# Three of the first loads of a LoRA feed-forward kernel issued from ScalarE's queue

**Trace summary.** How to read it: one execution, slowest core, us unless ns; L and a number is a source line. 1 busy time by engine, 2 the same in 40 slices (tenths; PEclk the granted TensorE clock), 3 DMA queues, 4 the chain that set the end, 5 groups by cost and what they waited for, 6 DMA issues and landing times.

```text
span 227.8 us, 2480 instructions
## 1 busy us (share of the span) xinstructions
PE 206.0 (90%) x1088; PEld 74.7 (33%) x1088; DVE 84.9 (37%) x106; ACT 24.8 (11%) x62; POOL 3.0 (1%) x12
## 2 busy tenths in 40 slices
PE   7499999999999999999999999999999998988600
PEld 3155556444334333323233232322322212213100
DVE  2000001000000100128759486694856915836900
ACT  2000011000001000123021130201312100210000
POOL 0000040000000000000000000000000000000000
PEclk9769999999999999999999999999999769999555
DMA  6999999999999999999999999999999999999995
GB/s 249 426 428 428 430 447 452 426 403 460 437 397 429 466 391 434 463 391 457 403 426 434 417 434 427 426 434 426 426 443 413 429 440 426 432 426 429 437 426 227
DMA packets 5914, 95.65 MB, mean 420 GB/s; under 512 B 656, under 2 KB 656, under 8 KB 656
## 3 DMA queue, kind: packets, MB, share of 16 engines
q1 hardware_dynamic: 3600, 61.95, 63.9%
q10 hardware_dynamic: 2304, 33.56, 34.5%
HBM read 61.95 MB, written 33.55 MB: 419 GB/s over the span
## 4 chain that ended last, share of the span: by engine, by line
PE 65%; DMA 20%; DVE 9%; ACT 1%; issue 0%; SPq 0%
PE y_ps L222 25%; PE bx_ps L261 9%; DMA out_y<-xs 9%; PE y_ps L307 9%; PE m_ps L292 9%; DVE xs L467 8%; DMA xs<-in_x 7%; PE y_ps L214 7%; DMA xs<-in_w_gq 4%; PE m_ps L283 2%; PE y_ps L215 2%; PE bx_ps L268 1%; PE y_ps L243 1%; ACT m_sb L417 1%; PE y_ps L234 0%
## 5 line engine op out<-in xcount | busy, mean ns | idle before, releaser
L467 DVE TENSOR_TENSOR xs<-y_ps,xs 128x1024 f32<-128x1024 f32 x64 | 75.0, 1219 | 37.5 <-PE y_ps L307 37.3
L222 PE MATMUL y_ps<-xs,head_sb 128*128 128x512 f32 x128 | 57.5, 598 | 0.0
L307 PE MATMUL y_ps<-xr,m_sb 16*128 16x512 f32 x256 | 45.5, 665 | 2.4 <-ACT m_sb L417 1.4
L222 PEld LDWEIGHTS y_ps<-xs,head_sb 128*128 128x128 f32 x128 | 23.5, 190 | 30.9 <-issue 30.9
L261 PE MATMUL bx_ps<-xs,b_sb 128*32 128x512 f32 x256 | 31.9, 598 | 0.5 <-DMA xs<-in_x 0.5
L292 PE MATMUL m_ps<-up_sb,g_scaled 128*16 128x512 f32 x256 | 31.6, 627 | 0.2 <-DVE g_scaled L457 0.2
L307 PEld LDWEIGHTS y_ps<-xr,m_sb 16*128 16x128 f32 x256 | 14.7, 188 | 27.5 <-DVE xs L467 13.5
L214 PE MATMUL y_ps<-xs,head_sb 128*128 128x512 f32 x32 | 19.2, 685 | 3.2 <-DMA xs<-in_w_gq 3.2
L447 DVE TENSOR_REDUCE neg_max<-m_ps 128x1 f32<-128x8 f32 x8 | 1.3, 159 | 40.5 <-PE m_ps L274 40.5
L292 PEld LDWEIGHTS m_ps<-up_sb,g_scaled 128*16 128x16 f32 x256 | 7.3, 101 | 23.6 <-issue 22.4
L261 PEld LDWEIGHTS bx_ps<-xs,b_sb 128*32 128x32 f32 x256 | 6.7, 109 | 22.4 <-issue 21.0
(11 more groups left out here) (34 smaller groups left out, 41.6 us busy)
## 6 DMA issues: line engine op xcount, KB each, us to landing
out_y<-xs ACTq DMA_DIRECT2D x16, 2048.0 KB, 19.7
xs<-in_x SPq DMA_DIRECT2D x4, 4096.0 KB, 23.2
xs<-in_x SPq DMA_DIRECT2D x8, 2048.0 KB, 17.1
xs<-in_w_main SPq DMA_DIRECT2D x4, 2048.0 KB, 25.3
xs<-in_w_main SPq DMA_DIRECT2D x2, 4096.0 KB, 18.5
xs<-in_w_gq SPq DMA_DIRECT2D x4, 1280.0 KB, 12.0
up_sb<-in_up SPq DMA_DIRECT2D x1, 4096.0 KB, 28.6
head_sb<-in_head SPq DMA_DIRECT2D x1, 1104.5 KB, 5.3
```

Source lines behind the costliest of these rows:

```text
L222: mm = nc.tensor.matmul(y_ps[:, j * S:(j + 1) * S], a_sb[:, n, :], w_ring[:, at, j * S:(j + 1) * S], start=(n == 0), stop=(n == C - 1))
L307: mm = nc.tensor.matmul(y_ps[:, bank * S:(bank + 1) * S], m_sb[rows, b % 2, i * P:(i + 1) * P], xr[rows, b % 2, :], start=True, stop=True)
L467: nc.vector.tensor_tensor(at, y_ps[:, pair:pair + 2 * S], at, ALU.add).then_inc(y_added, 1)
```

**Timings so far.**

| what | value |
| --- | --- |
| time, median of 3 runs | 229.69 us (229.26 to 229.75) |
| the profiled execution's own time | 229.6 us |
| its span in the profile | 227.8 us |
| PE (TensorE) busy | 206.0 us, 90% |
| DVE (VectorE) busy | 84.9 us, 37% |
| ACT (ScalarE) busy | 24.8 us, 11% |
| moved | 95.65 MB: 61.95 MB read, 33.55 MB written |
| queue of loads (q1), of stores (q10) | 63.9%, 34.5% of 16 DMA engines' span |
| mean granted TensorE clock | 0.931 |

**Task.**

```python
# x: 8 x 512 x 2048, ids: 8 adapter numbers, all float32
B_sel = B[ids]; A_sel = A[ids]                       # rank 16
Bx  = einsum('bni,bri->bnr', x, B_sel)
h   = einsum('bnr,bor->bno', Bx, A_sel)              # the input of the feed-forward part
base = einsum('bsi,oi->bso', h, W_org)               # W_org: 2048 x 2048
q = einsum('bi,ki->bk', h.mean(axis=1), Wq)
coeffs = softmax(einsum('bk,ek->be', q, keys) / sqrt(128))
hd = einsum('bsi,eir->bser', h, lora_down)           # 8 experts of rank 64
delta = einsum('be,bser,ero->bso', coeffs, hd, lora_up)
return x + base + delta
```

**Modification.** Whole samples 0 and 1 of x, and `up`, are issued from ScalarE's queue instead of SyncE's. On ScalarE, x 0 waits for the tenth gq chunk, as w 2 does on SyncE; `up` follows ScalarE's scaling of `ka`; x 1 follows `x_rows(0)` and the picking of b_tab's rows. SyncE's order of the other loads stays.

```diff
@@ SyncE
             load_w(2)
-            load_whole_x(0)
             load_w(3)
             load_w(4)
-            load_up()
             load_w(5)
-            sp.wait_ge(b_picked, NB)
-            load_whole_x(1)
             sp.wait_ge(w_used, 10)
             load_x(4, 0)
@@ ScalarE
+            def load_first_x(b):
+                act.dma_start(chunks(b, 0, C), x[b, :, :, :].rearrange("p c t -> p (c t)")).then_inc(x_whole[b], 16)
+
+            def load_up():
+                act.dma_start(up_sb[:, :, :].rearrange("p k m -> p (k m)"),
+                              up[:, :, :].rearrange("p k m -> p (k m)")).then_inc(up_in, 16)
...
+            act.wait_ge(gq_used, 10)
+            load_first_x(0)
             act.wait_ge(gq_used, C)
             nc.scalar.copy(g_sb[:, :], g_ps).then_inc(g_copied, 1)
...
             nc.scalar.mul(ka[:, :, :].rearrange("p b e -> p (b e)"), q_ps[:, 0:NB * E],
                           SCORE_SCALE).then_inc(ka_copied, 1)
+            load_up()
             quarters(0)
             x_rows(0)
+            act.wait_ge(b_picked, NB)
+            load_first_x(1)
             exponentials(0)
```

More of the change, by code:

```diff
@@ L175, in load_whole_x @@
                 sp.dma_start(chunks(b, 0, C), x[b, :, :, :].rearrange("p c t -> p (c t)")).then_inc(x_whole[b], 16)
-            def load_up():
-                sp.dma_start(up_sb[:, :, :].rearrange("p k m -> p (k m)"),
-                             up[:, :, :].rearrange("p k m -> p (k m)")).then_inc(up_in, 16)
             sp.dma_start(head_sb[:, :], head).then_inc(head_in, 16)
```

**Effect.** The edit cost 6.8% of the run time.

With the change the kernel takes 245.31 us (median of 6 runs, 243.19 to 246.31), the kernel before 229.72 us on the same chip: a ratio of 1.0676, 95% interval 1.0652 to 1.07. The profiled execution took 245.68 us; its span is 243.9 us instead of 227.8, 16.1 us more. The same 95.65 MB are moved, and the engines' busy times hardly change: PE 205.6 us, DVE 84.9, ACT 24.7.

A forecast was written before the change was run, and what follows sets the result against it. It took DMA traffic, some 428 GB/s, as the bound: a 9.5 us TensorE stall plus up to 3 us of slow clock leaves DMA dry for 5 to 7 and 2 to 3 us, losing 8 to 10: 238.5 us, range 230.5 to 242.5.

The forecast's parts named there:

- DMA traffic bounds the kernel, and the change takes no byte away: From the second slice to the 39th: DMA engines move some 428 GB/s, the bytes do not change, little to gain.
- W chunks 4 to 7 come too late, and TensorE stands: Before W chunk 4: the 4.2 MB, issued beside x 0, land after 46.5 us, when TensorE wants them.
- The two queues share evenly, so the chunks land near 56 us, after some 7 us of older work: a stand of 9.5 us: From 23.55 us: W chunks 4 to 7 get half the rate throughout, land near 56; TensorE stands about 9.5 us.
- The slow clock adds up to 3 us: Behind TensorE's stand for W chunks 4 to 7: matmuls restart at the slow clock, up to 3 us more.
- The first loads are all in at 78 us, the next come near 82 and 84, and the DMA engines are dry for 5 to 7 us, and for 2 to 3 ahead of sample 2: After 32.6 MB land by about 78 us: x 4's first half near 82, x 1 some 2 us later; two DMA gaps.
- Everything after is DMA-bound and keeps the loss: After the DMA engines' dry stretches, to the end: the loss of 8 to 10 us stays.
- Sample 1 of x, issued behind sample 0's rows: On ScalarE's queue: x 1 is issued some 2 us after x 4's first half, which comes near 82 us.

**Why the prediction was right in its mechanism and wrong in its size.**

The main cause: moving sample 0 of x and `up` (8.4 MB) to a second queue let them run beside W chunks 4 to 7 (one transfer of 4.2 MB), which are needed first. These chunks landed at 61.0 us instead of near 41, TensorE stood 16.0 us and lost 2.0 us more to the slow clock; every load that waits for a used chunk was issued 16.5 us later, and the DMA engines, which bound this kernel, were idle for 13.1 us between 70 and 110 us. With all loads in one queue, and these two issued ahead of the chunks, the same stand (16.2 us) and 244.92 us came out.

- *DMA traffic bounds the kernel, and the change takes no byte away.* Right: 95.65 MB both times, and 439 GB/s with two queues of loads against 445 with one.
- *W chunks 4 to 7 come too late, and TensorE stands.* Right in place and in releaser.
- *The two queues share evenly, so the chunks land near 56 us, after some 7 us of older work: a stand of 9.5 us.* This is the step that failed, by its size: they landed at 61.0 and the stand was 16.0. Not the even split was wrong: from the issue at 21.9 to 61.0 us SyncE's queue moved 8.36 MB and ScalarE's 8.39, and by 55.7 us, about where the sum has the landing, SyncE's queue had started 15.78 of the 15.81 MB that it had been given up to and with these chunks (11.6 of older loads, 4.2 of theirs). But a transfer has landed when the last of its 16 parts is in, and for that part the sum had no term. The 4-byte packets that end the parts began from 56.3 to 58.0 us for fifteen of them and at 60.5 for the last; in the kernel before, fifteen from 39.3 to 40.0 and the last at 40.9. So the landing came 5.3 us after the bytes had been started instead of 2.6, and in the end all of x 0 and `up` had come in as the chunks did (`up` landed at 61.2 us). 8.4 MB at 430 GB/s are 19.5 us, and 41.5, the landing before, and 19.5 make 61.0. Why one part lags, and why further with two queues at work, is not shown. Some 1.6 us of the stand have another source: TensorE ran the 16 chunks ahead of W (`gq`) 1.6 us earlier in this execution than in the trace of the kernel before. The transfers were then issued 1.6 us earlier too, onto as much more older work, and TensorE stood longer instead.
- *The slow clock adds up to 3 us.* Measured 2.0: the 24 matmuls behind the stand took 12.40 us instead of 10.4, with the granted clock at 0.50 (1.2 of 2.4 GHz) from 61 to 64 us and 0.88 from 64 to 67.
- *The first loads are all in at 78 us, the next come near 82 and 84, and the DMA engines are dry for 5 to 7 us, and for 2 to 3 ahead of sample 2.* The first end was right: the share falls to 0.39 in the stretch from 77 to 80 us. The next loads came at 87.84 and 88.71, so the first hole was some 11 us (2.3 and 8.9 in the stretches from 70 to 90 us); the second was 1.9. The larger hole is the mis-sized stand handed on.
- *Everything after is DMA-bound and keeps the loss.* Right, and a little is added. Summing rate times length of the stretches, the changed kernel is 13.9 us behind at 110 us (40.5 MB against 46.5, at 430 GB/s) and 15.0 at 150 us (57.0 against 63.4), and ends 16.1 us behind. From 120 to 150 us it moved 406 to 418 GB/s at a share of 1.00 to 1.01; the kernel before moved 419 to 431 in the same part of its work, 16.5 us earlier. Why the mix of loads and stores ran slower there was not tried.
- *Sample 1 of x, issued behind sample 0's rows.* It was counted into the hole, and rightly not as its cause. With it alone put back on SyncE's queue the kernel took 245.54 us, the hole only moving to 90 to 110 us; with it alone on ScalarE's queue the time was 230.43 us, not to be told from the kernel before.

The forecast was 238.5 us with a range up to 242.5; the time was 245.31. The predicted order of events holds. Its first term, the landing of four chunks, was 5.0 us short, and that is most of the 6.8 us by which the time was off. Also, of 10 to 12 us of delay the forecast let 8 to 10 come through to the end; of the 16.5 measured, 15.6 did.

**What to carry to other kernels.**

In a kernel bound by DMA, like this one, the order in one queue of loads decides which lands first: with the same loads in one queue, `up` and sample 0 ahead of the four chunks instead of behind, the chunks landed at 61.1 us instead of 41.5. Moving a load to another queue added no bandwidth here (439 GB/s against 445): it lets the load run beside what is needed sooner. So ask for each load left behind when it will land if all that runs beside it goes first, which here gave the measured 61.0 us where an even split of bytes gave 56, and when it is wanted. And follow a stand of the compute engine on to the loads that wait for it: here the DMA engines stayed full while TensorE stood, but from 17 us after the end of the stand they had nothing left to do until the next load was issued.

**What the runs showed of the hardware.**

Two queues with work did not get equal bytes in every stretch, though they did from the issue of W chunks 4 to 7 to their landing (8.36 and 8.39 MB in 39 us). From 24 to 41 us in the changed kernel, ScalarE's 144 packets carried 4.19 MB, 29 kB each, and SyncE's 265 packets 3.26 MB, 12 kB each. From 50 to 60 us, with the four chunks and up in the queues, it was 2.13 MB in 80 packets (27 kB) and 2.15 MB in 98 (22 kB). So where the packets differed most in size, the queue with the larger ones moved more bytes in fewer packets; where they were nearly alike, the bytes were too. That the packets' size sets the split is only argued; no run changed it alone. The Trainium skill, in "DMA: Bandwidth & Descriptors", section "Queues, rings and completion order", has each DMA engine go round the queues that have work and switch at whole packets. This trace agrees in that both queues advance together, but 144 against 265 of the profile's packets are not one for one.

The parts of one transfer do not end together, and one part is behind the rest. Of the 16 packets of 4 bytes that end the transfer of W chunks 4 to 7, the last began 0.9 us after the fifteenth before, and 2.5 us after it in the changed kernel.

A lead of 1.7 us in the front did not show in the time of one execution: with sample 1 alone on ScalarE's queue TensorE began W chunk 0 at 28.18 us, before it had been at 29.85, and both spans are 227.8 us. That execution also had a stand of 2.43 us later on, so it does not show alone what the lead was worth.
